# Packed slot tables, and counts in parts of four and three tiles with sums between them

### What is the reference?

```python
def spmm(rows, cols, vals, x):                       # L0, six times
    msgs = x[cols] * vals[:, None]
    return jax.ops.segment_sum(msgs, rows, num_segments=N)
...
h = jnp.einsum('nd,rdf->rnf', x, W)                  # L1, two layers
msg = h[edge_type, src]
agg = jax.ops.segment_sum(msg, dst, num_segments=x.shape[0])
return agg + x @ root + bias
...
e = B_inv[:, None] * jax.ops.segment_sum(xt[node_idx], edge_idx, ...)     # L2, two layers, each there and back
out = D_inv[:, None] * jax.ops.segment_sum(e[edge_idx], node_idx, ...)
...
m = jax.nn.relu(jnp.concatenate([h[src], efeat], axis=-1) @ W_msg + b_msg)   # L3, two layers
agg = jax.ops.segment_sum(m, dst, num_segments=h.shape[0])
```

### What does the change do?

- Register tables are packed: seven slots of four bits in a word (`slots_of7`), four blocks of eight bits in a word (`blks_of4`). TensorE's queue loads the word and works each address out by shift, mask, multiply and, in the counts, add. A typed step loads 2 words for its blocks and 3 for each group of 7 (two limits, one word), where it loaded 8 and 8.
- The weighted pass goes in groups of 7 tiles with 4 buffers (it was 8 with 3).
- Each count group of 7 becomes parts of 4 and 3, each with its own wait for cleared banks, its own selection buffer and its own signal; there are still 4 buffers, now of a part each. ScalarE's limits (`full_c`) count parts.
- In a typed step the order is part, two sums, part, two sums, part, two sums, part, two sums. VectorE makes the selection of the sums first and the four of the counts after it.

```diff
-GA = 8
-GC = 7
-TP = -(-(EDGES // P + PAIRS + 1) // (GA * GC)) * GA * GC
-NGA, NGC = TP // GA, TP // GC
+GT = 7
+TP = -(-(EDGES // P + PAIRS + 1) // (8 * GT)) * 8 * GT
+NGT = TP // GT
+CPART = [(0, 4), (4, 7)]
 PRING, CRING = 16, 8
 CHUNKS = -(-PAIRS // 2)
-RA = 3
+RA = 4
...
-        slot_a, slot_c = table(TP), table(TP)
-        free_a, free_c = table(NGA), table(NGC)
+        slots_of7 = table(NGT)
+        free_at = table(2 * NGT)
         full_a, full_c = table(CHUNKS), table(CHUNKS)
-        blk64 = table(TILES)
+        blks_of4 = table(TILES // 4)
...
             def weighted_group(i, s):
-                free = nc.tensor.value_load(free_a[0:1, bass.ds(i * RA + s, 1)], min_val=1, max_val=CHUNKS)
-                _, cols = nc.values_load_multi_w_load_instructions(
-                    slot_a[0:1, bass.ds(i * (RA * GA) + s * GA, GA)], engines=[mybir.EngineType.PE],
-                    min_val=0, max_val=(PRING - 1) * SB, skip_runtime_bounds_check_because="slots are 0..15")
+                g = i * RA + s
+                free = nc.tensor.value_load(free_at[0:1, bass.ds(g * 2 + 1, 1)], min_val=1, max_val=CHUNKS)
+                _, w = nc.values_load_multi_w_load_instructions(
+                    slots_of7[0:1, bass.ds(g, 1)], engines=[mybir.EngineType.PE], min_val=0, max_val=(1 << 28) - 1,
+                    skip_runtime_bounds_check_because="seven slots of four bits")
                 pe.wait_ge(a_free, free)
                 pe.wait_ge(a_sel, i * RA + (s + 1))
-                for j in range(GA):
-                    last = nc.tensor.matmul(ps[:, bass.ds(cols[j], SB)], to_f[s][:, j, :], from_f[s][:, j, :],
+                for j in range(GT):
+                    c = ((w[0] >> (4 * j)) & (PRING - 1)) * SB
+                    last = nc.tensor.matmul(ps[:, bass.ds(c, SB)], to_f[s][:, j, :], from_f[s][:, j, :],
                                             start=False, stop=False, skip_group_check=True)
                 last.then_inc(a_used, 1)
...
-            def sum_group(n, i, s):
+            def load_blocks(i, s):
+                _, w = nc.values_load_multi_w_load_instructions(
+                    blks_of4[0:1, bass.ds(i * (RING * GRP // 4) + s * (GRP // 4), GRP // 4)], engines=[mybir.EngineType.PE],
+                    min_val=0, max_val=(NB << 24) - 1, skip_runtime_bounds_check_because="four blocks of eight bits")
+                return w
+
+            def sum_tiles(n, s, w, j0, j1):
 
                 q = PASSES[n]
                 d = F
-                g = GPP * GATHERS.index(n)
-                _, at = nc.values_load_multi_w_load_instructions(
-                    blk64[0:1, bass.ds(i * (RING * GRP) + s * GRP, GRP)], engines=[mybir.EngineType.PE],
-                    min_val=0, max_val=(NB - 1) * d, skip_runtime_bounds_check_because="blocks are 0..24")
-                if q.get("attr"):
-                    l0 = GPP * (n - (NPASS - 2))
-                    pe.wait_ge(att_relu, i * RING + (l0 + s + 1))
-                else:
-                    pe.wait_ge(gathered[s], i * (16 * GRP) + 16 * GRP * (ITERS * GATHERS.index(n) + 1))
-                pe.wait_ge(sel_ready, i * RING + (g + s + 1))
-                for j in range(GRP):
+                for j in range(j0, j1):
                     rhs = (relu_ring if q.get("attr") else msg_ring)[:, s, j * d:(j + 1) * d]
-                    last = nc.tensor.matmul(ps[:, bass.ds(at[j], d)], sel_ring[:, s, j, :], rhs,
+                    c = ((w[j // 4] >> (8 * (j % 4))) & 31) * d
+                    last = nc.tensor.matmul(ps[:, bass.ds(c, d)], sel_ring[:, s, j, :], rhs,
                                             start=False, stop=False, skip_group_check=True)
-                last.then_inc(summed, 1)
-
-            def count_group(m, i, k):
-                s = k % RC
-                free = nc.tensor.value_load(free_c[0:1, bass.ds(i * (2 * RING) + k, 1)], min_val=1, max_val=CHUNKS)
-                _, cols = nc.values_load_multi_w_load_instructions(
-                    slot_c[0:1, bass.ds(i * (2 * RING * GC) + k * GC, GC)], engines=[mybir.EngineType.PE],
-                    min_val=4 * BANK, max_val=8 * BANK - SB, skip_runtime_bounds_check_because="slots are 0..7")
-                pe.wait_ge(c_free[m], free)
-                pe.wait_ge(c_sel[m], i * (2 * RING) + (k + 1))
-                for j in range(GC):
+                return last
+
+            def sum_group(n, i, s):
+
+                w = load_blocks(i, s)
+                pe.wait_ge(att_relu, i * RING + (GPP * (n - (NPASS - 2)) + s + 1))
+                pe.wait_ge(sel_ready, i * RING + (GPP * GATHERS.index(n) + s + 1))
+                sum_tiles(n, s, w, 0, GRP).then_inc(summed, 1)
+
+            def load_slots(i, k):
+                g = i * (2 * RING) + k
+                _, free = nc.values_load_multi_w_load_instructions(
+                    free_at[0:1, bass.ds(g * 2, 2)], engines=[mybir.EngineType.PE], min_val=1, max_val=CHUNKS)
+                _, w = nc.values_load_multi_w_load_instructions(
+                    slots_of7[0:1, bass.ds(g, 1)], engines=[mybir.EngineType.PE], min_val=0, max_val=(1 << 28) - 1,
+                    skip_runtime_bounds_check_because="seven slots of four bits")
+                return free, w[0]
+
+            def count_tiles(m, i, k, h, free, w):
+                u = 2 * k + h
+                s = u % RC
+                pe.wait_ge(c_free[m], free[h])
+                pe.wait_ge(c_sel[m], i * (4 * RING) + (u + 1))
+                for j in range(*CPART[h]):
+                    c = ((w >> (4 * j)) & (CRING - 1)) * SB + 4 * BANK
+                    to, of = to_b[s][:, j - CPART[h][0], :], from_b[s][:, j - CPART[h][0], :]
                     if m == 0:
-                        last = nc.tensor.matmul(ps[:, bass.ds(cols[j], SB)], to_b[s][:, j, :], from_b[s][:, j, :],
-                                                start=False, stop=False, skip_group_check=True)
+                        last = nc.tensor.matmul(ps[:, bass.ds(c, SB)], to, of, start=False, stop=False,
+                                                skip_group_check=True)
                     else:
-                        for h in range(2):
-                            last = nc.tensor.matmul(ps[:, bass.ds(cols[j] + h * P, P)], from_b[s][:, j, h * P:(h + 1) * P],
-                                                    to_b[s][:, j, :], start=False, stop=False, skip_group_check=True)
+                        for o in range(2):
+                            last = nc.tensor.matmul(ps[:, bass.ds(c + o * P, P)], of[:, o * P:(o + 1) * P], to,
+                                                    start=False, stop=False, skip_group_check=True)
                 last.then_inc(c_used[m], 1)
...
                         for s in range(RING):
+                            blocks = load_blocks(i, s)
                             for k in range(2):
-                                count_group(m, i, 2 * s + k)
-                            sum_group(n, i, s)
+                                free, w = load_slots(i, 2 * s + k)
+                                for h in range(2):
+                                    count_tiles(m, i, 2 * s + k, h, free, w)
+                                    if k == 0 and h == 0:
+                                        pe.wait_ge(gathered[s], i * (16 * GRP) + 16 * GRP * (ITERS * m + 1))
+                                        pe.wait_ge(sel_ready, i * RING + (GPP * m + s + 1))
+                                    j = 4 * k + 2 * h
+                                    last = sum_tiles(n, s, blocks, j, j + 2)
+                            last.then_inc(summed, 1)
...
-            step(v.tensor_scalar(blk64[:, :], ps[r, 2 * BANK:2 * BANK + TILES], -1.0, float(F), ALU.add, ALU.mult))
-            mark(v.tensor_scalar(slot_a, pair_i[r, :], PRING - 1, 8, ALU.bitwise_and, ALU.logical_shift_left))
-            step(v.tensor_scalar(tmp_i[r, :], pair_i[r, :], CRING - 1, 8, ALU.bitwise_and, ALU.logical_shift_left))
-            step(v.tensor_scalar(slot_c, tmp_i[r, :], float(4 * BANK), None, ALU.add))
+            step(v.tensor_scalar(blk_i[r, :], ps[r, 2 * BANK:2 * BANK + TILES], -1.0, None, ALU.add))
+            b4 = blk_i[r, :].rearrange("p (g j) -> p g j", j=4)
+            step(v.tensor_copy(blks_of4, b4[:, :, 0]))
+            for j in range(1, 4):
+                step(v.scalar_tensor_tensor(blks_of4, b4[:, :, j], 8 * j, blks_of4, ALU.logical_shift_left, ALU.bitwise_or))
+            step(v.tensor_scalar(tmp_i[r, :], pair_i[r, :], PRING - 1, None, ALU.bitwise_and))
+            t7 = tmp_i[r, :].rearrange("p (g j) -> p g j", j=GT)
+            step(v.tensor_copy(slots_of7, t7[:, :, 0]))
+            for j in range(1, GT):
+                step(v.scalar_tensor_tensor(slots_of7, t7[:, :, j], 4 * j, slots_of7, ALU.logical_shift_left, ALU.bitwise_or))
             step(v.tensor_scalar(tmp_i[r, :], pair_i[r, :], 1, None, ALU.logical_shift_right))
```

(97 more changed lines are left out.)

### What does the profiler show before the change?

One profiled execution on the slowest core, in us unless ns is written; L12 is line 12 of the kernel. 1 busy time (PEld: TensorE's weight loads), 2 busy tenths in 40 slices (PEclk: granted clock), 3 DMA queues, 4 the chain that ended last, 5 costly groups with the idle time before them and its releaser, 6 DMA issues.

```text
span 5611.5 us, 78574 instructions
## 1 busy us (share of the span) xinstructions
PE 4099.4 (73%) x24934; PEld 3635.8 (65%) x24949; DVE 1509.1 (27%) x3497; ACT 859.0 (15%) x1332; POOL 2622.4 (47%) x2473
## 2 busy tenths in 40 slices
PE   5700196999998898665576544569999788878886
PEld 5700175899897697344354443459999677767776
DVE  5500196600000001454444443420000211111112
ACT  0300057000000000035400234100000111111111
POOL 1677787870000000577654765610000477747774
PEclk9999999999897698555555555569999555555555
DMA  3020035497583586223322334138788222222222
GB/s 120 16 48 2 17 136 200 146 309 236 180 279 126 193 285 198 73 93 129 114 28 69 83 103 121 43 82 280 252 266 285 63 49 51 50 33 52 49 51 31
DMA packets 483571, 693.04 MB, mean 124 GB/s; under 512 B 185887, under 2 KB 280498, under 8 KB 475666
## 3 DMA queue, kind: packets, MB, share of 16 engines
q1 hardware_dynamic: 404050, 608.37, 33.6%
q0 software_dynamic: 78272, 69.08, 6.6%
q10 hardware_dynamic: 1152, 14.48, 0.6%
HBM read 522.88 MB, written 168.80 MB: 123 GB/s over the span
## 4 chain that ended last, share of the span: by engine, by line
PE 48%; POOL 27%; issue 14%; ACT 4%; DVE 3%; DMA 2%; ACTq 1%; DVEq 0%; POOLq 0%; SPq 0%
PE ps L709 25%; POOL arena L578 21%; POOL records_p L546 7%; PE ps L671 5%; PE ps L731 5%; PE ps L749 3%; PE ps L830 3%; ACT arena L961 2%; PE ps L861 2%; ACT ps L963 1%; PE ps L821 1%; PE ps L602 1%; PE ps L834 1%; PE ps L745 1%; ACT arena L998 1%
## 5 line engine op out<-in xcount | busy, mean ns | idle before, releaser
L578 POOL DMA_INDIRECT arena<-table,arena x1664 | 1756.5, 1056 | 2539.0 <-DMA table<-arena 1916.7
L709 PEld LDWEIGHTS ps<-arena 128*128 128x128 f32 x12500 | 1411.2, 193 | 19.3 <-DMA arena<-adj 10.5
L709 PE MATMUL ps<-arena 128*128 x12500 | 1412.8, 276 | 13.7 <-DMA arena<-adj 13.5
L731 PE MATMUL ps<-arena 128*128 128x64 f32 x3328 | 763.5, 424 | 403.7 <-issue 180.4
L731 PEld LDWEIGHTS ps<-arena 128*128 128x128 f32 x3328 | 725.4, 330 | 484.0 <-issue 484.0
L671 PE MATMUL ps<-arena 128*128 128x256 f32 x1456 | 344.9, 394 | 440.0 <-DVE arena L1261 391.8
L671 PEld LDWEIGHTS ps<-arena 128*128 128x128 f32 x1456 | 279.4, 196 | 506.4 <-issue 468.9
L566 POOL DMA_INDIRECT records_d<-arena,slot_d x391 | 463.5, 1185 | 121.1 <-issue 118.0
L546 POOL DMA_INDIRECT records_p<-arena,slot_p x391 | 379.9, 972 | 271.4 <-DVEq L1202 147.4
L961 ACT COPY arena<-ps 128x512 f32<-128x512 f32 (+1 forms) x489 | 286.0, 585 | 1133.1 <-PE ps L749 498.0
L1295 DVE TENSOR_TENSOR arena<-iota_b,arena 128x896 bf16<-128x896 bf16 x208 | 228.2, 1097 | 696.8 <-PE ps L749 391.3
(11 more groups left out here) (222 smaller groups left out, 2368.6 us busy)
## 6 DMA issues: line engine op xcount, KB each, us to landing
arena<-adj SPq DMA_DIRECT2D x750, 320.0 KB, 3.4
arena<-cnt_s SPq DMA_DIRECT2D x250, 320.0 KB, 3.4
arena<-cnt_d SPq DMA_DIRECT2D x250, 320.0 KB, 3.4
adj<-arena SPq DMA_DIRECT2D x25, 1600.0 KB
cnt_d<-arena SPq DMA_DIRECT2D x25, 1600.0 KB, 5.4
cnt_s<-arena SPq DMA_DIRECT2D x25, 1600.0 KB, 7.3
arena<-table,arena POOLq DMA_INDIRECT x1664
arena<-records_d SPq DMA_DIRECT2D x104, 256.0 KB, 3.0
```

The source lines that it names most:

```text
L578: nc.gpsimd.indirect_dma_start(out=msg_ring[:, s, j * F:(j + 1) * F], out_offset=None, in_=tables[n], in_offset=bass.IndirectOffsetOnAxis( ...
L709: last = nc.tensor.matmul(ps[:, c:c + P], adj_ring[:, j, k * P:(k + 1) * P], of[:, bass.ds(b, 1), :].rearrange("p a d -> p (a d)"), start= ...
L731: last = nc.tensor.matmul(ps[:, bass.ds(at[j], d)], sel_ring[:, s, j, :], rhs, start=False, stop=False, skip_group_check=True)
```

### What were the times without the change?

| what | us |
|---|---|
| time, median of 3 runs (5616.32 to 5618.86) | 5617.72 |
| the profiled execution: its time, its span | 5613.34, 5611.5 |
| TensorE matmul busy, weight load busy | 4099.4, 3635.8 |
| GpSimd busy | 2622.4 |
| VectorE busy, ScalarE busy | 1509.1, 859.0 |
| typed pass 6 in the chain of waits: from its table stored to its last sum | 2294.1 to 2920.3 |
| typed pass 7, the same | 3001.8 to 3719.1 |
| weighted pass: first selection to its last matmuls in the chain | 678.2 to about 1070 |

### Did it help?

New time over old: 1.0163, so slower.

The changed kernel is slower: 5,708.77 us median (5,704.96 to 5,713.65) against 5,617.02 us beside it, a ratio of 1.0163 with a 95% interval of 1.0148 to 1.0178, so 92 us more. The forecast was 5,475 us.

The account below looks back on a forecast made before the run. GpSimd's gathers were to bound each typed pass at about 590 + 14 us, against 626 and 717; 125 us counted there plus 20 in the weighted pass gave 5,618 - 145 = 5,473, forecast as 5,475 us, range 5,400 to 5,560.

Parts of the forecast that it names:

- Packing leaves 8 loads a step instead of 24.: Typed passes, TensorE's queue: packed tables cut register loads from 24 to 8 a step; no separate time given.
- the sum: Whole kernel: 125 us off the typed passes and perhaps 20 us off the weighted pass, 5,618 - 145 = 5,473 us.
- the sentence on the other side: Typed steps: unpacking adds 2 us to each of 104 and bank gain is lost, about 5,800 us; slower 0.05.
- The 180.4 us of issue in front of the sums: TensorE's stops for register loads before the sums, 180.4 us over the run in the kernel before.
- Most bank waits should hide.: Typed passes: smaller parts, and sums running while ScalarE clears, should hide most of 92.7 + 86.7 us of bank waits.
- The floor by gathers, 590 + 14 us a pass: Typed passes: 416 gathers at 1.42 us take about 590 us, plus some 14 us at the end.
- The weighted pass, 20 us less: Weighted pass: bank waits are 46.6 us, matmuls cost the same, and shorter groups free perhaps 20 us.

### Why was the prediction wrong?

The main cause of the slowdown is the register arithmetic that unpacks the addresses on TensorE's queue. Each operation holds the queue for 97 ns, the distance between two starts in the trace; the 22 tiles of a typed step (14 of counts, 8 of sums) bring some 42 of them, 4.1 us, between the matmuls. With one address worked out for a whole part, pair of sums or weighted group, and the matmuls, waits and transfers kept (so that tiles are added into the first one's place, a changed computation), the time is 5,409.6 us (ratio 0.9616 to the kernel before), against 5,708.8 us (1.0163) with all of them. Nearly the same arithmetic added to a kernel with parts but unpacked tables cost 602 us.

Point by point:

- *"Packing leaves 8 loads a step instead of 24."* This step failed, and so did what stood behind it, that each table entry is a load of its own. One load instruction fetched a whole group: five a step before and after. Packing makes them shorter, 1.94 us to 0.55 and 1.71 us to 0.31, which freed 394 us of queue time in the two typed passes. The benefit was real, but of another kind, and not all of it could be had as time: where the table of blocks was only moved to a better address, the loads of the two typed passes got some 160 us shorter and the passes 76 us.
- *The arithmetic was left out of the sum.* This is the term that turned the forecast: the sum put it at nothing. It stood only in the sentence on the other side, as 2 us a step with the bank gain lost beside it, 5,800 us, and the chance of a slower kernel was put at 0.05. The bank gain was not lost. The arithmetic is about 4.1 us a step, 421 us in the two typed passes, which eats the 394 us. With packing alone (and the weighted pass in groups of 7) the kernel took 1.0088 of the time before. The 180.4 us of issue in front of the sums was a sign that TensorE's queue, not its array, was short of time, and I proposed to load that queue further without pricing it.
- *Where work stands in the queue counts as well.* Before, the queue sent a count tile every 0.115 us to an array that takes 0.213 us, so it ran ahead, and a part of the long loads passed under matmuls: 686 us of loads in the two typed passes stood against 329 us of waits for issue. With two more operations a tile it sends one every 0.327 us. The array then follows the queue, and little is hidden: 292 us of loads, yet 364 us of waits for issue, and 194 us more in which matmuls count as busy for the same products.
- *"Most bank waits should hide."* Right: the waits of the counts for cleared banks fell from 179.4 to 50.7 us. But parts bring two-word limits (a load of 547 ns instead of 307 ns) into the same queue, which has no time to spare, and more waits, whose share no run shows. On top of packing they made the kernel 0.75 points slower, and with unpacked tables the kernel with parts took 1.0243 of the time before (this holds its weighted pass in groups of 7, 48 us longer).
- *The floor by gathers, 590 + 14 us a pass.* The idea was right and the size too high: with the arithmetic mostly gone the passes take 563.5 and 567.9 us and wait 201.2 us for gathers. GpSimd then handles 114 gathers in 150 us, 1.32 us each, where the prediction took the 106 of the kernel before, 1.42 us each, for the fastest rate; why a gather got shorter stays open. Had unpacking been free, the time might have been about 5,410 us, better than the 5,475 us that I forecast. This is an estimate: that kernel still does some of the unpacking, and it lacks a like number of address operations that the kernel before has. So the forecast described a kernel without the cost of its own mechanism.
- *The weighted pass, 20 us less.* It got 35 us longer (392.7 to 427.4 us) by the same arithmetic in its queue: a group of 8 tiles took 3.72 us with no gap, a group of 7 now takes 3.28 us of matmuls and at least 0.23 us of gap for issue, so 3.51 us for seven tiles where 3.25 us would keep the old pace. With one address a group, still in groups of 7, this pass takes 382.6 us.

Left open: how the extra cost of the parts divides among limits, waits and the order of the queue was not measured singly.

### What carries over to other kernels?

When an engine shows "issue" waits between its instructions, count what its queue does for each of them, and price it by the distance between two starts in the trace (here 97 ns), not by the recorded length (36 ns). Register arithmetic for dynamic addresses has to be paid where the queue doesn't outrun the array, as here (0.327 us of queue for a tile of 0.213 us). Before table entries are packed, look at how long the loads are and at what address they start (eight words took 1,937 ns before and 593 ns after the tables were moved); to move a table was the cheaper cure here, 5,544.6 us against 5,627.9 us with nothing changed but the places of the register tables.

### What did the runs show of the hardware that I had not expected?

- A load of one word into a register of TensorE's queue took 301 to 308 ns in the median, by line and run, one of two words 546 to 549 ns. One of eight words took 593 ns from a table that starts at a multiple of 16 words of `arena` (L723 of the run with the moved table), but 1,937 ns from a table that starts one word past a multiple of 8 (L720 of the kernel before), and as long from one that starts 6 words past a multiple of 16 (L715 of the run with parts and ready addresses). That is 74 ns and 242 ns a word. Seven words at steps of seven took 1,060 ns at best and 1,707 ns in the median (L738 of the kernel before).
- An ALU_OP, one operation of the register arithmetic, was recorded with 36 ns and took 97 ns of the queue. Adding 584 us of them by this count to a kernel whose queue was already the limit made it 602 us longer, nearly one for one.
